# Query gathers in 32 bits with two pairs of PSUM banks, in a two-layer graph attention kernel

**Profiler page.** One profiled execution on the slowest core, in us unless ns is written; L12 is line 12 of the kernel. 1 busy time (PEld: TensorE's weight loads), 2 busy tenths in 40 slices (PEclk: granted clock), 3 DMA queues, 4 the chain that ended last, 5 costly groups with the idle time before them and its releaser, 6 DMA issues.

```text
span 2670.6 us, 44122 instructions
## 1 busy us (share of the span) xinstructions
PE 1663.1 (62%) x11693; PEld 1464.5 (55%) x11694; DVE 1457.5 (55%) x2484; ACT 911.8 (34%) x1616; POOL 1486.9 (56%) x1584
## 2 busy tenths in 40 slices
PE   7556655556766766676544665555666776666655
PEld 6455555545665655565533555545556665555544
DVE  8755445445555555655463544444555555565645
ACT  3223222223444444443232222222343443444422
POOL 0445556555556555566635555555655665565664
PEclk9677777777778688677666777776777768777767
DMA  2433334443434434444423333434433444444443
GB/s 69 136 110 111 113 116 128 125 124 119 125 122 128 126 124 133 128 130 143 134 81 105 121 102 120 126 118 129 123 121 116 127 134 122 123 132 130 129 138 96
DMA packets 120300, 322.97 MB, mean 121 GB/s; under 512 B 31459, under 2 KB 43684, under 8 KB 120170
## 3 DMA queue, kind: packets, MB, share of 16 engines
q0 software_dynamic: 75072, 205.10, 26.7%
q1 hardware_dynamic: 44292, 115.07, 12.8%
q10 hardware_dynamic: 838, 1.60, 0.2%
HBM read 313.45 MB, written 9.73 MB: 121 GB/s over the span
## 4 chain that ended last, share of the span: by engine, by line
issue 21%; PE 21%; DVE 21%; another core or an unknown queue 20%; DVEq 10%; ACT 4%; ACTq 2%; DMA 1%; POOL 0%; POOLq 0%
PE ps L1350 8%; PE ps L1332 7%; DVE dots L1079 5%; DVE prod L1069 4%; DVEq L354 4%; DVE hot L987 2%; DVEq L388 2%; ACT dist L697 2%; PE ps L1309 1%; DVE msg L1101 1%; DVE acc L982 1%; PE ps L1303 1%; DVE q_parts L834 1%; DVEq L982 1%
## 5 line engine op out<-in xcount | busy, mean ns | idle before, releaser
L561 POOL DMA_INDIRECT kv<-kv_tab,src_idx x1564 | 1483.1, 948 | 1157.2 <-PE ps L1350 441.4
L1350 PE MATMUL ps<-msg,hot 128*128 128x136 f32 x3896 | 766.1, 366 | 373.1 <-DVE acc L982 195.8
L1350 PEld LDWEIGHTS ps<-msg,hot 128*128 128x128 f32 x3896 | 702.8, 266 | 434.3 <-issue 299.4
L1332 PE MATMUL ps<-q_parts,hotT 128*128 x5844 | 562.9, 268 | 511.1 <-DVE prod L1069 231.7
L1332 PEld LDWEIGHTS ps<-q_parts,hotT 128*128 x5844 | 492.7, 122 | 584.2 <-issue 565.5
L1069 DVE TENSOR_TENSOR prod<-kv,ps 128x1024 f32<-128x1024 f32 (+1 forms) x198 | 238.5, 1204 | 374.5 <-remote 307.0
L987 DVE SCALAR_TENSOR_TENSOR hot<-dst_col,neg_base,ps 128x1024 f32<-128x1024 f32 (+1 forms) x246 | 311.9, 1268 | 116.6 <-issue 115.1
L700 ACT ACTIVATE hotT<-dist 128x1024 bf16 x246 | 259.9, 1057 | 326.8 <-remote 242.6
L697 ACT ACTIVATE dist<-dst_rows,neg_node 128x1024 bf16<-128x1024 int32 x246 | 282.4, 1148 | 157.4 <-issue 151.0
L1101 DVE TENSOR_TENSOR msg<-kv,ps 128x1024 f32<-128x1024 f32 (+1 forms) x198 | 238.8, 1206 | 107.6 <-issue 70.9
L706 ACT ACTIVATE msg<-att 128x64 f32<-128x64 f32 (+1 forms) x198 | 49.6, 251 | 622.4 <-DVE att L1084 424.2
(11 more groups left out here) (215 smaller groups left out, 997.4 us busy)
## 6 DMA issues: line engine op xcount, KB each, us to landing
dst_rows<-in_dst SPq DMA_DIRECT2D x194, 512.0 KB
kv<-kv_tab,src_idx POOLq DMA_INDIRECT x1564
kv_tab<-qkv SPq DMA_DIRECT2D x25, 128.0 KB
kv_tab<-qkv SPq DMA_DIRECT2D x3, 768.0 KB
out_tab<-z SPq DMA_DIRECT2D x24, 64.0 KB
out<-out_tab SPq DMA_DIRECT2D x1, 1498.5 KB
hot<-in_L_gnn_W SPq DMA_DIRECT2D x2, 256.0 KB
w<-in_L_gnn_W SPq DMA_DIRECT2D x2, 256.0 KB
```

Of the source, the lines that this page charges most:

```text
L561: pool.indirect_dma_start(kv[:, u, c, :], None, kv_tab[l][:, :], bass.IndirectOffsetOnAxis(ap=src_idx[:, c, at(g)], axis=0)).then_inc(kv_i ...
L1332: last = MM(qd[:, c * P:(c + 1) * P], hotT[:, bass.ds(pr % 2, 1), c * P:(c + 1) * P], q_parts[:, at(t), k * D:(k + 1) * D], start=first an ...
L1350: last = MM(agg, hot[:, u % 2, c, :], msg[:, u % 2, c, :], start=(c == 0), stop=(c == nch - 1))
```

**Starting point.**

- median of 3: 2680.85 us (2666.61 to 2681.93)
- profiled execution: 2672.49 us, span 2670.6 us
- TensorE matmul busy: 1663.1 us (62%)
- VectorE busy: 1457.5 us (55%)
- ScalarE busy: 911.8 us (34%)
- GpSimd busy: 1486.9 us (56%)
- mean granted TensorE clock: 0.739 of full speed
- chain that ended last, largest shares: issue 21%, PE 21%, DVE 21%, unknown queue 20%, DVEq 10%

**Computes.**

```python
for l in range(L):
    xn = _layernorm(x, ln1_g[l], ln1_b[l])
    deg = jax.ops.segment_sum(jnp.ones_like(src, dtype=x.dtype), src, num_segments=n)
    deg = (deg - deg.mean()) / (jnp.std(deg, ddof=1) + 1e-06)
    xp = xn + xn @ Wpos[l] + bpos[l] + deg[:, None] * Wdeg[l][0] + bdeg[l]
    q, k, v = ((xp @ W[l] + b[l]).reshape(n, H, HD) for W, b in ((Wq, bq), (Wk, bk), (Wv, bv)))
    att = jnp.einsum('ehd,ehd->eh', q[dst], k[src]) / scale
    att = jnp.nan_to_num(jnp.clip(att, -50.0, 50.0), nan=0.0, posinf=50.0, neginf=-50.0)
    ...
    aggr = jax.ops.segment_sum((v[src] * alpha[:, :, None]).reshape(-1, D), dst, num_segments=n)  # alpha: softmax over dst
    x = x + (aggr @ Wo[l] + bo[l])
    h = jax.nn.gelu(_layernorm(x, ln2_g[l], ln2_b[l]) @ W1[l] + b1[l], approximate=False)
    x = x + (h @ W2[l] + b2[l])
return _layernorm(x_in + x)
```

**Change tried.**

`q_parts` (three bf16 parts of the queries, made at the start of each layer by ScalarE and VectorE) is gone; the gather reads the 32 bit queries in `qkv`. `qd` is two pairs of PSUM banks, by the parity of the group. `hotT` holds 32 bit one-hots in three buffers: one for the first tile of even groups, one for odd, one for all further tiles. The gather of group g+1 waits for the product of group g-1. A product of zeros ends each gather and signals it. `lanes`, `z2T` and `qkv` of the slots move to other banks, and two waits come with that.

```diff
-        q_parts = sb("q_parts", [P, NT, 3 * D], BF16)
+        late = sb("late", [P, NT * 3 * D], BF16)
-        hotT = sb("hotT", [P, 2, GE], BF16)
+        hotT = late[:, 0:6 * GE].bitcast(F32).rearrange("p (b e) -> p b e", e=GE)
...
-        qd = ps[:, 0:2, :].rearrange("p b n -> p (b n)")
+        qd = [ps[:, b:b + 2, :].rearrange("p b n -> p (b n)") for b in (0, 3)]
-        lanes = ps[:, 3, 0:P]
+        lanes = ps[:, 7, P:2 * P]
-                   "y": bank(6, P), "z2T": bank(4, P), "qkv": bank(4, 3 * D)}
+                   "y": bank(6, P), "z2T": ps[:, 5, P:2 * P], "qkv": ps[:, 6, P:P + 3 * D]}
...
@@ ScalarE
-                for i in range(NU):
-                    tb = slice(UN * i, UN * i + UN)
-                    if l == 0:
-                        act.wait_ge(qkv_done, UN * i + UN)
-                    nc.scalar.activation(q_parts[:, tb, 0:D], qkv[:, tb, 0:D], ACT.Copy).then_inc(q_part[0], 1)
-                for i in range(NU):
-                    tb = slice(UN * i, UN * i + UN)
-                    act.wait_ge(q_rest, l * NU + i + 1)
-                    nc.scalar.activation(q_parts[:, tb, D:2 * D], acc[:, tb, 0:D], ACT.Copy).then_inc(q_part[1], 1)
...
-                    with act.Fori(a, b) as pr:
-                        t = tile_of(act, pr, shift)
-                        act.wait_ge(hotT_ready[l], pr + 1)
-                        nc.scalar.activation(dist[:, :], dst_rows[:, r, :], ACT.Abs, bias=neg_node[:, at(t)]).then_inc(dist_done[l], 1)
-                        act.wait_ge(dist_done[l], pr + 1)
-                        act.wait_ge(hotT_used[l], pr + 1)
-                        nc.scalar.activation(hotT[:, bass.ds(pr % 2, 1), :], dist[:, :], ACT.Relu, bias=1.0, scale=-1.0).then_inc(hotT_ready[l], 1)
+                    if before is not None:
+                        act.wait_ge(q_done[l], before)
+                    one_hot(a, shift, r, half)
+                    act.sem_inc(far_used[l], 1)
+                    with act.If(b > a + 1):
+                        with act.Fori(a + 1, b) as pr:
+                            act.wait_ge(far_used[l], pr + 2)
+                            one_hot(pr, shift, r, 2)
...
                     if even and runs(slot, 2):
+                        if l < L - 1 and runs(slot, 0):
+                            act.wait_ge(agT_ps[l], slot + 1)
                         copy_z2T(slot - 2, 0, in_slot)
@@ VectorE
-                    dve.wait_ge(q_part[0], l * NU + i + 1)
-                    nc.vector.tensor_tensor(rest(tb), qkv[:, tb, 0:D], q_parts[:, tb, 0:D], ALU.subtract).then_inc(q_rest, 1)
...
-                    nc.vector.tensor_tensor(q_parts[:, tb, 2 * D:3 * D], rest(tb), q_parts[:, tb, D:2 * D], ALU.subtract).then_inc(q_part[2], 1)
...
                         with dve.Fori(a + 1, b) as pr:
+                            dve.wait_ge(exp_done[l], weighed)
                             dve.wait_ge(agg_done[l], pr)
...
-                    dve.wait_ge(hotT_used[l], b + 2)
+                    if isinstance(g, int) and g == NG - 1:
+                        dve.wait_ge(far_used[l], b + 2)
+                    dve.wait_ge(q_done[l], g + 1)
                     nc.vector.tensor_tensor(prod[:, 0:full].rearrange("p (c d) -> p c d", d=D), kv[:, u, 0:nch, 0:D],
-                                            qd[:, 0:full].rearrange("p (c d) -> p c d", d=D), ALU.mult).then_inc(prod_done[l], 1)
+                                            qd[u % 2][:, 0:full].rearrange("p (c d) -> p c d", d=D), ALU.mult).then_inc(prod_done[l], 1)
@@ TensorE
-                    if not (isinstance(g, int) and g == 0):
-                        pe.wait_ge(prod_done[l], g)
-                    def gather_pair(pr, first):
+                    if not (isinstance(g, int) and g < 2):
+                        pe.wait_ge(prod_done[l], g - 1)
+                    def gather_pair(pr, buf):
                         t = tile_of(pe, pr, shift)
                         pe.wait_ge(hotT_ready[l], pr + 2)
                         for c in range(chunks_of(g)):
-                            for k in range(3):
-                                last = MM(qd[:, c * P:(c + 1) * P], hotT[:, bass.ds(pr % 2, 1), c * P:(c + 1) * P],
-                                          q_parts[:, at(t), k * D:(k + 1) * D], start=first and c % 4 == 0 and k == 0,
-                                          stop=True, skip_group_check=True)
-                        last.then_inc(hotT_used[l], 1)
-                    gather_pair(a, True)
+                            last = MM(qd[u % 2][:, c * P:(c + 1) * P], hotT[:, buf, c * P:(c + 1) * P], qkv[:, at(t), 0:D],
+                                      start=buf < 2 and c % 4 == 0, stop=True, skip_group_check=True)
+                        return last
+                    gather_pair(a, u % 2)
                     with pe.If(b > a + 1):
                         with pe.Fori(a + 1, b) as pr:
-                            gather_pair(pr, False)
+                            gather_pair(pr, 2).then_inc(far_used[l], 1)
+
+                    MM(qd[u % 2][:, 0:P], zeros[:, :], zeros[:, :], start=False, stop=True, skip_group_check=True).then_inc(q_done[l], 1)
```

More of the change, by code:

```diff
@@ L173, in gnn_program @@
         slot_tab = sb("slot_tab", [1, NSLOT + 2], I32)
+        hotT = late[:, 0:6 * GE].bitcast(F32).rearrange("p (b e) -> p b e", e=GE)
+        spare = late[:, 6 * GE:6 * GE + 3 * D]
         kv_flat = kv[:, :, :, :].rearrange("p s c d -> p (s c d)")
@@ L189, in gnn_program @@
         low = prod[0:1, 700:700 + NG]
-        qf = q_parts[:, :, :].rearrange("p t d -> p (t d)")
         def carve(at, *shape):
@@ L194, in carve @@
             sizes = {f"d{k}": n for k, n in enumerate(shape)}
-            return qf[:, at:at + math.prod(shape)].rearrange(f"p ({names}) -> p {names}", **sizes)
+            return late[:, at:at + math.prod(shape)].rearrange(f"p ({names}) -> p {names}", **sizes)
         hot_lo = [carve(i * LO * HB, HB, LO) for i in range(HOTS)]
@@ L202, in gnn_program @@
         src_lo = count_bufs[2].bitcast(BF16).rearrange("p (c two) -> p c two", two=2)
-        src_hi = hotT[:, :, :].rearrange("p b e -> p (b e)")[:, 0:2 * EC].rearrange("p (c two) -> p c two", two=2)
+        src_hi = count_bufs[0].bitcast(BF16).rearrange("p (c two) -> p c two", two=2)
         src_ci = prod[:, 0:EC].bitcast(I32)
@@ L284, in gnn_program @@
         layer_done = sem("layer_done")
-        q_part = sems("q_part", 3)
-        q_rest = sem("q_rest")
+        far_used = sems("far_used")
+        q_done = sems("q_done")
         self_prod = sem("self_prod")
@@ L295, in gnn_program @@
         hotT_ready = sems("hotT_ready")
-        hotT_used = sems("hotT_used")
         prod_done = sems("prod_done")
@@ L671, in _ @@
                     act.wait_ge(layer_done, l)
-                for i in range(NU):
-                    tb = slice(UN * i, UN * i + UN)
-                    if l == 0:
-                        act.wait_ge(qkv_done, UN * i + UN)
-                    nc.scalar.activation(q_parts[:, tb, 0:D], qkv[:, tb, 0:D], ACT.Copy).then_inc(q_part[0], 1)
-                for i in range(NU):
-                    tb = slice(UN * i, UN * i + UN)
-                    act.wait_ge(q_rest, l * NU + i + 1)
-                    nc.scalar.activation(q_parts[:, tb, D:2 * D], acc[:, tb, 0:D], ACT.Copy).then_inc(q_part[1], 1)
-                    if l == 0 and i < 2:
-                        (fold_cols, fold_scaled)[i](1)
-                act.sem_inc(hotT_used[l], 2)
+                else:
+                    act.wait_ge(qkv_done, NT)
+                    fold_cols(1)
+                    fold_scaled(1)
+                act.sem_inc(far_used[l], 2)
                 act.sem_inc(hotT_ready[l], 1)
@@ L687, in _, with one_hot, one_hots @@
                     act.wait_ge(tab_ready, 1)
-                def one_hots(word, d, r, n):
+                def one_hot(pr, shift, r, buf):
+                    t = tile_of(act, pr, shift)
+                    act.wait_ge(hotT_ready[l], pr + 1)
+                    nc.scalar.activation(dist[:, :], dst_rows[:, r, :], ACT.Abs, bias=neg_node[:, at(t)]).then_inc(dist_done[l], 1)
+                    act.wait_ge(dist_done[l], pr + 1)
+                    nc.scalar.activation(hotT[:, buf, :], dist[:, :], ACT.Relu, bias=1.0, scale=-1.0).then_inc(hotT_ready[l], 1)
+                def one_hots(word, d, r, n, half, before=None):
                     a = word(d - 1)[0]
@@ L712, in _ @@
                 word = pair_words(act, 0)
-                one_hots(word, 0, 0, 0)
+                one_hots(word, 0, 0, 0, 0)
                 if l == 0:
                     fold_kept(1)
-                one_hots(word, 1, 1, 0)
+                one_hots(word, 1, 1, 0, 1)
                 def edge_group(word, d, g, u, r, n, slot=None):
@@ L737, in edge_group @@
                     if not isinstance(g, int) or g + 2 < NG:
[L738 to L742, removed]
+                        one_hots(word, d + 2, r, n, u % 2, g + 1)
```

(20 more changed lines are left out.)

**Predicted.** GpSimd's kv gather was taken to bound the edge loop, and where it stands still, the compute freeing its slots. Half to two thirds of 227 us, 125 us with the splits, off 2680.85 gave 2555 us, between 2460 and 2670.

**After the run.** Faster: a run takes 2.2% less time than it did.

| | before | after |
|---|---|---|
| median | 2676.99 us (10 runs, 2666.61 to 2681.93) | 2619.22 us (10 runs, 2602.01 to 2636.86) |
| ratio | | 0.978, 95% interval 0.975 to 0.981 |
| profiled execution, its span | 2672.49, 2670.6 us | 2615.1, 2613.2 us |
| TensorE matmul busy | 1663.1 us | 1670.3 us |
| instructions, all engines | 44122 | 37844 |

The account below looks back on a forecast made before the run.

Parts of the forecast that it names:

- groups of two tiles: Edge loop: groups where taking the query gather's time out of the chain from product to sum was to help most.
- the early gather: TensorE, edge loop: with two PSUM pairs, group g+1's query gather goes right behind the sum of g-1; 231.7 us idle before.
- the term for the split of the queries into bf16 parts: Start of each layer: the split of the queries goes, saving an estimated 10 us or two.
- GpSimd's gathers and waits set the pace: Edge loop: GpSimd's kv gather bounds it (1483.1 us), and where that stands still (1157.2 us idle), the compute freeing its slots.
- the step that failed: Edge loop: the query gather runs while kv rows land, leaving the product-to-sum chain; half to two thirds of 227 us saved.
- 227 us of GpSimd's waiting: Edge loop: most that could be saved, 441 us of GpSimd's waits for TensorE sums less 214 us still paid.
- a floor: GpSimd, edge loop: every group was taken to pay about 2.1 us waiting on GpSimd's own transfers.
- up to 236 us more of TensorE's time: TensorE's query gather: 8 matmuls in 32 bits replace 24, an estimated 0.96 us more for each of 246 pairs.
- the length falls into idle time: TensorE, edge loop: the longer 32 bit gather was expected mostly in idle time, since single-tile groups have slack.
- The feared outcome: Two-tile or FFN groups: TensorE bounds, longer gathers delay sums, half of 236 us shows, near 2780 us; slower by over 1%: 0.12.

**Why the prediction was right in its direction and wrong in its size.**

The forecast was that TensorE, with two pairs of PSUM banks, gathers the queries of a group one group earlier and so hides that time, most of all in groups that touch two tiles; some 125 us were to come off. It was 58 (2677.0 to 2619.2). The main cause of these, as the traces place it (one profiled execution each, from product to product, both layers): the groups with FFN work (36 to 84 of a layer's 99) went from 1230 to 1182 us, 48 less, and the way from the start of the last evacuation of layer 0 to the first product of layer 1, where the queries were split before, from 61.5 to 45.2 us, 16 less. In groups 0 to 35, where groups of two tiles are dense and the forecast saw most of the gain, nothing came off: 928 to 935 us. TensorE's results were held there while GpSimd gathered.

How much of it is the early gather, the heart of the prediction, holds for one chip only. There the kernel took 2615.88 us as changed and 2657.66 with the gather put back behind the product: 42 of that chip's 54 us. On another chip the late gather alone gave 98 us against the kernel before, and the nearest thing to the changed kernel there, with its destination rows written to one partition, only 59 (that edit left the kernel before where it was, 1.0007). By this comparison the early gather costs time there. The saving in the FFN groups does not hang on the early place: with the late gather they took 1163 and 1188 us in two executions. What in the rest of the change brings it no run took apart.

Right: it got faster, and the term for the split of the queries into bf16 parts, forecast at an estimated 10 us or two, fits the 16 us between the layers. That GpSimd's gathers and waits set the pace fits what the runs show, though the 60.1 us that its idle time fell by prove little, since its busy time did not change. The stronger signs are that the kernel took 1906.7 us with transfers that GpSimd issues in 0.54 us instead of 0.95, and 2506.9 us with one pause put into each group's gathers.

Wrong, the step that failed: the gather goes in "while the kv rows of g are still landing, so its time leaves the chain from product to sum", so that half to two thirds of 227 us of GpSimd's waiting, the most that was to be had, come off. GpSimd's waits for TensorE fell by 66 us (626.5 to 560.5). The step took it that TensorE finishes work while GpSimd gathers. It often does not. A sum whose records ended at 368.79 was signalled at 381.92, after GpSimd's unbroken run of 16 gathers, the last of them issued at 378.13, had landed; of 234 sums 99 came late. With plain transfers of as many bytes in place of the indirect gathers, all 246 sums were signalled on time. The reading that follows, an argument from these traces: an earlier gather often does not end earlier by its own length, but at GpSimd's next pause. The hold is not the whole of the miss, though: with plain transfers, where nothing is held, groups 0 to 35 took 595 us before the change and 596 after it, on two occasions. So the saving does not show there either, and what bounds the kernel then no run took apart.

There was a side that the prediction did not look for: results that come in a bunch can release two slots at once, and GpSimd then issues 16 gathers with no pause. Before, all runs in the loop were of 8, but for the layers' ends; after the change 27 were of 16, and after each GpSimd waited 6.91 us. The early gather is not what makes them: with the gather late there were 23 and 11. The waits behind the 186 runs of before summed to 597 us, those behind the 159 of after to 540 us: 57 us, as much as the measured gain. With a pause of GpSimd after the first four of a group's eight gathers no run of 16 is left, and the changed kernel took 2506.9 us, 109 less, though GpSimd pays 439 us for it: it waited 560 us before. That gain lies in groups 0 to 35 (935 to 827 us).

Wrong in its reading, near in its number: the 2.1 us of waiting behind a group was called a floor, GpSimd's wait for its own transfers. The program has no such wait: in the loop GpSimd waits only for a sum of TensorE. Nor does it need the pause, as the runs of 16 show. It is the time from the last issue to the landing, when most of TensorE's late results come. The Trainium skill, page "DMA: Bandwidth & Descriptors", section "Anatomy of one DMA — SWDGE (gpsimd) path", gives about 2.0 us of fixed cost to such a transfer, most of it the receipt of the last write; the trace agrees on the size, with 2.26 us for each pause, and what it is made of no run here shows.

Mis-sized: the 32 bit gather was to cost up to 236 us more of TensorE's time. Its busy time rose by 15 us (562.9 to 578.3) in the changed kernel, where the granted clock also rose from 0.739 to 0.782. At the full clock (granted 1.00, in the kernels with plain transfers) 16 passes in 32 bits took 1.95 us where 24 bf16 matmuls took 1.73. The Trainium skill, page "FP8 and Floating Point Precision", section "TensorE Precision Notes", counts four passes for a true fp32 product; the trace has 0.244 us for one 32 bit matmul and 0.072 for one in bf16, 3.4 times. That the length falls into idle time held as long as GpSimd gathered indirectly: with a single bf16 pass TensorE was busy 305 us less and the kernel was still only 49 us faster than before. The feared outcome, TensorE as the bound, did not come. With plain transfers the changed kernel was the slower one, 1906.7 us against 1882.4, with TensorE busy for 75% and 70% of the span; that TensorE is the reason was not tested.

What holds TensorE inside the chip is not settled. The traces show when it is held and released. The broadcasts of destination rows are not the cause: written to one partition they left the kernel before unchanged (1.0007, 0.9985 to 1.0029) and the late results stayed. The pause was not tried in the kernel before, so what the change is worth beside it is not known.

**What to carry to other kernels.**

Where an engine's semaphore comes long after its records end, compare the moment with other engines' work before counting on overlap: work that is started earlier may not end earlier. When one engine's long run of transfers delays another's results, look at how long the unbroken runs are; here a wait added in the middle of each group's gathers was worth more (109 us) than the whole change (58 us). A wait that looks like the floor of an engine is tested by the places where the engine goes without it. And what one step of a change is worth on one chip is to be measured on a second before it is called the cause: here the early gather's 42 us had the other sign on a second chip, by the nearest comparison there.

**What the runs showed of the hardware that was not expected.**

While GpSimd issued indirect gathers (0.95 us each, 1.25 us apart), TensorE's semaphore updates came up to 17.6 us after the sum had begun (7.1 before the change), and often 1.5 to 2.25 us after GpSimd finished issuing a run's last gather, about when it lands (83 of 84 late sums before, 67 of 99 after). In the place shown, records of matmuls behind the sum stood 0.7 us or more apart where 0.11 to 0.23 us is usual, while VectorE and ScalarE had been idle for 10 us. With plain transfers issued by GpSimd (0.54 us each) no update was late, and the kernel took 0.714 of the time. The mean granted clock of TensorE was 0.685 with the single bf16 pass (busy 51% of the span), 0.739 in the kernel before (62%), 0.782 in the kernel after (64%), and 0.896 and 0.903 with the plain transfers, after (75%) and before (70%).
